# Two of three loads of experts' offsets into TensorE's registers moved into the loop over blocks (one Trainium2 core)

## The chip, the cores and the metric

The kernel runs on one core of one Trainium2 chip. The metric is device time in microseconds of one execution. Beside it the text uses one profiled execution, with its own time and its span on the core.

## The reference

Two transformer-like layers work on 2048 tokens of width 128 in float32. Each is modulated by a small vector: a layernorm, a mixer (a selective scan in layer 0, linear attention in layer 1), and behind a second layernorm a feed-forward part with 8 experts, of which each token uses the best 2. The change is in this last part only:

```python
logits = xt @ Wg.T
scores = softmax(logits)
w, idx = top_k(scores, 2);  w = w / (w.sum(-1) + 1e-20)
h = silu(einsum('td,ehd->teh', xt, W1)) * einsum('td,ehd->teh', xt, W3)   # width 352 in layer 0, 256 in layer 1
out = einsum('teh,edh->ted', h, W2)
y = einsum('te,ted->td', cw, out)
```

## The kernel before

Each engine has an instruction stream of its own, written out by hand; semaphores order them. `moe` is called once for each layer (`f0`, `f1`; the profile's rows leave the number out and print `_f`); the texts call the calls the first and the second expert stage.

A stage has three pieces. **Routing**, mostly on VectorE: it ranks the 2 x 2048 pairs of token and expert, sorts them by expert into NB = 39 blocks of 128 rows, and makes three small tables: `src` (which token each row of a block takes), `dest` (where its result goes), and `which_i` (for each block its expert's number times the width, as an offset into the weights). TensorE takes `which_i` into its registers with `values_load_multi_w_load_instructions`, three instructions of 13 values (L427 to L432, in the profile line L429), behind the semaphore `which_ready`.

**The loop over blocks.** For block b GpSimd gathers 128 rows of the normed tokens from HBM (`gather`, L539), six blocks ahead. TensorE transposes them (`turn`, L439; its wait on `gathered` is part of that instruction, the wait on `xt_ready` ahead of it is L438), VectorE copies them to SBUF (L651), TensorE multiplies them by the expert's W1 and W3 (`gate_up`, L446, with `ds(expert[b], width)` as the place in the weights), ScalarE and VectorE form the hidden rows (L504, L658), TensorE transposes these (`turn_hidden`, L454), ScalarE copies them (L511), TensorE multiplies them by W2 (`down`, L463), VectorE copies the result (L663), and GpSimd scatters it to HBM (L547).

TensorE's order is staggered: step i of its loop does `turn(i + 2)`, `gate_up(i + 1)`, `turn_hidden(i)`, `down(i - 1)`, behind `turn(0)`, `turn(1)`, `gate_up(0)`. GpSimd's is: gathers 0 to 5, then for each b a wait for result b, scatter b, gather b + 6.

**Combining.** When all scatters have landed, SP loads the rows back (L398), ScalarE and VectorE weigh and add them (L524, L680), TensorE transposes them (L482), and VectorE adds them to x (L684).

In the code the loads stand right ahead of the wait for the weights and of `turn(0)`.

Of the kernel before, what the change touches and what calls it, by code (L numbers as in the profile page):

```python
# [16 lines left out]
P = 128  # L17
# [10 lines left out]
NE = 8  # L28
NB = 2 * T // P + NE - 1
# [11 lines left out]
def build(nc, a, out):  # L41
    top = ExitStack()
    with top:
        def sb(name, shape, dt=F32, on=top, **kw):
            return on.enter_context(nc.sbuf_tensor(name, shape, dt, **kw))
# [10 lines left out]
        def bank(b, n=1):  # L56
            return PS[:, b * CH:(b + n) * CH]
# [247 lines left out]
        def moe(tag, layer, width, den_eps, with_bias, gate_col, w1, w3, w2, weights_loaded, n_weights,  # L305
# [5 lines left out]
            with ctx:  # L311
                KC = -(-width // P)
# [13 lines left out]
                count = sb(f"count_{tag}", [P, 4, NE], on=ctx)  # L326
# [12 lines left out]
                which_i = sb(f"which_i_{tag}", [P, NB], I32, on=ctx)  # L339
# [47 lines left out]
                @block.sync  # L387
                def _(sp):
                    for c in range(0 if given else NC):
                        sp.wait_ge(rows_ready, c + 1)  # L390
                        sp.dma_start(h_rows[c * CH:(c + 1) * CH].rearrange("(t p) d -> p t d", p=P),
                                     rows[:, c * TPC:(c + 1) * TPC, :]).then_inc(rows_stored, 16)
                    issue(sp, loads)
                    sp.wait_ge(scattered, 16 * NB)
                    for c in range(NC):
                        for k in range(2):
                            part = y_rows[k * T + c * CH:k * T + (c + 1) * CH]
                            sp.dma_start(yb[:, k, c * TPC:(c + 1) * TPC, :],  # L398
                                         part.rearrange("(t p) d -> p t d", p=P)).then_inc(y_loaded[c], 16)
                    if store is not None:  # L400
                        for c in range(NC):
                            tok = slice(c * CH, (c + 1) * CH)
                            sp.wait_ge(added, c + 1)
                            sp.dma_start(store[:, tok], x[:, tok]).then_inc(s_out, 16)
                        sp.wait_ge(s_out, 16 * NC)

                @block.tensor
                def _(pe):
                    for t in range(0 if given else NT):
                        mm = pe.transpose(PS[:, ROWS_BANK * CH + t * P:ROWS_BANK * CH + (t + 1) * P],  # L410
                                          h[:, t * P:(t + 1) * P], ident[:])
                        if t % TPC == TPC - 1:
                            mm.then_inc(rows_psum, 1)
                    pe.wait_ge(both_ready, 1)
                    pe.matmul(bank(RANK_BANK)[:, 0:NE * NT], before_less_one[:], both[:].rearrange("p e t -> p (e t)"),
                              start=True, stop=True, skip_group_check=True)
                    pe.matmul(bank(RANK_BANK)[:, NE * NT:2 * NE * NT], ones_bf[:], both[:].rearrange("p e t -> p (e t)"),
                              start=True, stop=True, skip_group_check=True).then_inc(ranked, 1)
                    pe.wait_ge(val_ready, 2)
                    for k in range(NK):  # L420
                        if k % 8 == 0:
                            pe.wait_ge(row_known, k // 8 + 1)
                        mm = pe.matmul(bank(BACK_BANK)[:, 0:2 * NB], in_row[:, k, :],
                                       val[:, k].rearrange("p v b -> p (v b)"), start=(k == 0), stop=(k == NK - 1))
                    mm.then_inc(inverse_psum, 1)
                    pe.wait_ge(which_ready, 1)
                    expert = []  # L427
                    for b in range(0, NB, NB // 3):
                        expert += nc.values_load_multi_w_load_instructions(  # L429
                            which_i[0:1, b:b + NB // 3], engines=[mybir.EngineType.PE], min_val=0,  # L430
                            max_val=(NE - 1) * KC * P,
                            skip_runtime_bounds_check_because="the least of a count and NE - 1, times KC * P")[1]  # L432
                    pe.wait_ge(weights_loaded, n_weights)

                    def turn(b):
                        pe.wait_ge(gathered[b % RX], 16 * (b // RX + 1))
                        if b >= 1:
                            pe.wait_ge(xt_ready, b)  # L438
                        pe.transpose(bank(XT_BANK)[:, 0:P], xb[:, b % RX, :], ident[:]).then_inc(xt_psum, 1)  # L439

                    def gate_up(b):
                        pe.wait_ge(xt_ready, b + 1)
                        if b >= RH:
                            pe.wait_ge(hid_ready, b - RH + 1)
                        for j, (w, done) in enumerate(((w1, gate_ready), (w3, up_ready))):
                            pe.matmul(bank(GU_BANK + b % RH * 2 + j)[:, 0:width], xt[:, b % RT, :],  # L446
                                      w[:, ds(expert[b], width)], start=True, stop=True).then_inc(done, 1)

                    def turn_hidden(b):
                        pe.wait_ge(hid_ready, b + 1)  # L450
                        if b >= RH:
                            pe.wait_ge(hidt_ready, b - RH + 1)
                        for k in range(KC):
                            mm = pe.transpose(bank(HT_BANK + b % RH)[:, k * P:(k + 1) * P],  # L454
                                              hid[:, b % RH, k * P:(k + 1) * P], ident[:])
                        mm.then_inc(hidt_psum, 1)

                    def down(b):
                        pe.wait_ge(hidt_ready, b + 1)
                        if b >= 1:  # L460
                            pe.wait_ge(ob_ready, b)
                        for k in range(KC):
                            mm = pe.matmul(bank(OUT_BANK)[:, 0:P],  # L463
                                           hidt[:, b % RH, k * P:(k + 1) * P], w2[:, ds(expert[b] + k * P, P)],
                                           start=(k == 0), stop=(k == KC - 1))
                        mm.then_inc(down_ready, 1)

                    turn(0)
                    turn(1)
                    gate_up(0)  # L470
                    for i in range(NB + 1):
                        if i + 2 < NB:
                            turn(i + 2)
                        if i + 1 < NB:
                            gate_up(i + 1)
                        if i < NB:
                            turn_hidden(i)
                        if i >= 1:
                            down(i - 1)
                    for t in range(NT):  # L480
                        pe.wait_ge(z_ready, t + 1)
                        mm = pe.transpose(PS[:, t * P:(t + 1) * P], z[:, t % RT, :], ident[:])  # L482
                        mm.then_inc(zt_psum, 1)
# [1381 lines left out]
```

## Time and profile before

| | us |
|---|---|
| three runs | 782.99, 784.73, 784.95 |
| median | 784.73 |
| profiled execution | 788.17 |
| its span on the core | 786.4 |

In that execution TensorE was granted a mean of 0.876 of its full clock. The first expert stage runs from some 305 to 463 us, its loop from 338 to 446; the second from 638 to the end, its loop from 664 to 768. "PE" in the rows is TensorE's array, "PEld" its loading of weights, "PEldq" its sequencer, "POOL" is GpSimd, "DVE" VectorE. An instruction that only sets registers or waits for a semaphore is not counted as busy; idling behind it is printed as "issue". The time of a DMA on GpSimd's rows is that of issuing it; its landing is told apart.

### The profile page before, as it was taken

Reading aid. Unit: us, or ns where it says so; the run is one execution under the profiler, and the core shown is the slowest. Engines: PE = TensorE matmul, PEld = TensorE weight load, DVE = VectorE, ACT = ScalarE, POOL = GpSimd, SP = SyncE. Lnnn points to the kernel's source line nnn. Section 1 sums busy time; section 2 is a strip of 40 time slices with the busy share of each in tenths; the row PEclk is TensorE's granted clock in tenths of the full one; section 3 lists DMA queues with packets and bytes.
Section 4 is the critical chain, followed back from the end, with each engine's and each line's share of the span. In section 5 each row is a group of like instructions: output and inputs, shape, how many; then the busy total and the mean of one; then the engine's idle time right before and its main releaser. Section 6 shows DMA issues by size and latency. Waiting matters only on the chain. (4 is left out here: it accounts for less than half of the span.)

```text
span 786.4 us, 8273 instructions
## 1 busy us (share of the span) xinstructions
PE 554.9 (71%) x2238; PEld 344.7 (44%) x2238; DVE 518.1 (66%) x836; ACT 344.4 (44%) x587; POOL 432.9 (55%) x346
## 2 busy tenths in 40 slices
PE   6781675777666778279998565999588823877772
PEld 3220221222222226156766433888357612666561
DVE  3576999999999963823333253999959645333333
ACT  4767543343443416223333245788643521322322
POOL 2162899897998961147777303886200002677760
PEclk9895699999999897579999957999799965999995
DMA  4000645334443407711111223100000010111115
GB/s 124 4 7 17 132 110 119 93 95 120 105 102 92 116 27 220 218 32 49 52 51 48 76 63 126 36 0 0 0 1 1 14 42 20 38 54 48 51 48 167
DMA packets 43976, 53.40 MB, mean 68 GB/s; under 512 B 6305, under 2 KB 28897, under 8 KB 43553
## 3 DMA queue, kind: packets, MB, share of 16 engines
q1 hardware_dynamic: 38944, 42.70, 20.0%
q0 software_dynamic: 4992, 10.23, 4.3%
q8 instruction: 19, 0.31, 0.2%
q14 instruction: 21, 0.16, 0.1%
HBM read 44.39 MB, written 8.52 MB: 67 GB/s over the span
## 5 line engine op out<-in xcount | busy, mean ns | idle before, releaser
L1079 PE MATMUL PS<-prod,ident 128*128 128x512 f32 x256 | 133.6, 652 | 38.7 <-POOL prod L1144 34.3
L1144 POOL TENSOR_TENSOR prod<-st,cs 128x1024 f32<-128x1024 f32 x64 | 149.1, 2357 | 17.3 <-DVE st L1183 17.3
L1183 DVE TENSOR_TENSOR_SCAN st<-PS,st,db 128x512 f32<-128x512 f32 x128 | 155.4, 1264 | 0.0
L1115 ACT ACTIVATE PS<-delta,a_neg 128x512 f32<-128x512 f32 x128 | 88.1, 691 | 118.8 <-DVE st L1183 115.1
L539 POOL DMA_INDIRECT xb_f<-h_rows_f,src_f x78 | 75.8, 971 | 60.5 <-DVE src_f L636 37.4
L547 POOL DMA_INDIRECT y_rows_f<-ob_f,dest_f x78 | 77.1, 988 | 47.8 <-DVE ob_f L663 29.5
L446 PE MATMUL PS<-expert_w,xt_f 128*128 x312 | 102.1, 451 | 0.0
L1079 PEld LDWEIGHTS PS<-prod,ident 128*128 128x128 f32 x256 | 49.6, 204 | 99.2 <-POOL prod L1144 53.2
L504 ACT ACTIVATE sg_f<-PS 128x352 f32<-128x352 f32 (+1 forms) x78 | 33.1, 424 | 119.8 <-PE PS L446 119.8
L658 DVE TENSOR_TENSOR hid_f<-sg_f,PS 128x352 f32<-128x352 f32 (+1 forms) x78 | 36.8, 471 | 70.0 <-PE PS L446 49.9
L446 PEld LDWEIGHTS PS<-expert_w,xt_f 128*128 128x128 f32 x312 | 55.6, 199 | 14.2 <-issue 1.2
L463 PE MATMUL PS<-expert_w,hidt_f 128*128 x390 | 57.0, 277 | 1.6 <-DVE ob_f L663 1.6
L1470 POOL TENSOR_TENSOR half<-sq 128x512 f32<-128x512 f32 x32 | 41.3, 1292 | 28.7 <-ACT sq L1433 27.8
L439 PE MATMUL PS<-ident,xb_f 128*128 128x128 f32 x78 | 25.4, 325 | 45.0 <-DMA xb_f<-h_rows_f,src_f 27.7
L1169 DVE TENSOR_TENSOR db<-u,PS 128x1024 f32<-128x1024 f32 x44 | 52.5, 1194 | 1.3 <-PE PS L1071 1.3
L463 PEld LDWEIGHTS PS<-expert_w,hidt_f 128*128 128x128 f32 x390 | 50.1, 193 | 2.3 <-issue 2.3
L529 POOL MEMSET cum_f<- 128x1 f32 x2 | 0.2, 100 | 91.8 <-POOLq L1524 77.0
L651 DVE COPY xt_f<-PS 128x128 f32<-128x128 f32 x78 | 22.5, 288 | 42.8 <-PE PS L439 42.6
L1132 POOL TENSOR_TENSOR db<-u,bb 128x1024 f32<-128x1024 f32 x20 | 47.3, 2364 | 0.0
L511 ACT ACTIVATE hidt_f<-PS 128x384 f32<-128x384 f32 (+1 forms) x78 | 34.1, 438 | 29.6 <-PE PS L454 29.6
L1071 PE MATMUL PS<-bc_split,sel 96*128 96x512 bf16 x44 | 18.8, 427 | 39.6 <-DVE db L1169 24.9
L663 DVE COPY ob_f<-PS 128x128 f32<-128x128 f32 x78 | 22.8, 292 | 27.4 <-PE PS L463 27.4
(272 smaller groups left out, 1021.3 us busy)
## 6 DMA issues: line engine op xcount, KB each, us to landing
cs<-bc_rows SPq DMA_DIRECT2D x64, 256.0 KB, 3.5
bb<-bc_rows SPq DMA_DIRECT2D x20, 256.0 KB, 4.2
yb_f<-y_rows_f SPq DMA_DIRECT2D x16, 256.0 KB, 5.0
expert_w<-in_w SPq DMA_DIRECT2D x2, 1408.0 KB, 8.0
expert_w<-in_w SPq DMA_DIRECT2D x4, 512.0 KB, 9.5
h_rows_f<-rows_f SPq DMA_DIRECT2D x8, 256.0 KB, 2.3
expert_w<-in_w SPq DMA_DIRECT2D x2, 1024.0 KB, 6.0
xb_f<-h_rows_f,src_f POOLq DMA_INDIRECT x78, 2.5
```

Source lines behind the costliest of these rows:

```text
L446: pe.matmul(bank(GU_BANK + b % RH * 2 + j)[:, 0:width], xt[:, b % RT, :], w[:, ds(expert[b], width)], start=True, stop=True).then_inc(done, 1)
L463: mm = pe.matmul(bank(OUT_BANK)[:, 0:P], hidt[:, b % RH, k * P:(k + 1) * P], w2[:, ds(expert[b] + k * P, P)], start=(k == 0), stop=(k == K ...
L539: pool.indirect_dma_start(xb[:, b % RX, :], None, h_rows, bass.IndirectOffsetOnAxis(ap=src[:, b:b + 1], axis=0)).then_inc(gathered[b % RX] ...
L547: pool.indirect_dma_start(y_rows, bass.IndirectOffsetOnAxis(ap=dest[:, b:b + 1], axis=0), ob[:, b, :], None).then_inc(scattered, 16)
L658: dve.tensor_tensor(hid[:, b % RH, 0:width], sg[:, b % RH, :], bank(GU_BANK + b % RH * 2 + 1)[:, 0:width], ALU.mult).then_inc(hid_ready, 1)
L1079: mm = pe.matmul(bank(Y_BANK + j), ident[:], prod[:, n % RP, j, :], start=(n == 0), stop=(n == NS - 1))
L1115: act.activation(bank(DA_BANK + (n % RA) * HV + j), delta[:, j, c * CH:(c + 1) * CH], ACT.Exp, scale=a_neg[:, j, n:n + 1]).then_inc(da_rea ...
L1132: pool.tensor_tensor(db[:, n % RB], u[:, :, c * CH:(c + 1) * CH], bb[:, g % RBB, :].unsqueeze(1).broadcast_to([P, HV, CH]), ALU.mult).then ...
L1144: pool.tensor_tensor(prod[:, n % RP], st[:, n], cs[:, n % RC, :].unsqueeze(1).broadcast_to([P, HV, CH]), ALU.mult).then_inc(prod_ready, 1)
L1169: dve.tensor_tensor(db[:, n % RB], u[:, :, c * CH:(c + 1) * CH], bank(B_BANK).unsqueeze(1).broadcast_to([P, HV, CH]), ALU.mult).then_inc(d ...
L1183: dve.tensor_tensor_scan(st[:, n, j, :], bank(DA_BANK + (n % RA) * HV + j), db[:, n % RB, j, :], initial=st[:, n, j, CH - 1:CH], op0=ALU.m ...
L1470: pool.tensor_tensor(half[:, s], sq[:, s, :, 0:DH // 2], sq[:, s, :, DH // 2:DH], ALU.add).then_inc(half_ready[s], 1)
```

## The change

The loads of 13 registers become a local function `offsets(k)`. The first is called where all three stood; the second at the start of step 6 of the loop (`PART // 2`), the third at the start of step 19. `expert` is filled as they come. It is the same in both stages.

```diff
                     expert = []
-                    for b in range(0, NB, NB // 3):
-                        expert += nc.values_load_multi_w_load_instructions(
-                            which_i[0:1, b:b + NB // 3], engines=[mybir.EngineType.PE], min_val=0,
+                    PART = NB // 3
+
+                    def offsets(k):
+
+                        expert.extend(nc.values_load_multi_w_load_instructions(
+                            which_i[0:1, k * PART:(k + 1) * PART], engines=[mybir.EngineType.PE], min_val=0,
                             max_val=(NE - 1) * KC * P,
-                            skip_runtime_bounds_check_because="the least of a count and NE - 1, times KC * P")[1]
+                            skip_runtime_bounds_check_because="the least of a count and NE - 1, times KC * P")[1])
+
+                    offsets(0)
                     pe.wait_ge(weights_loaded, n_weights)
...
                     gate_up(0)
                     for i in range(NB + 1):
+                        if i in (PART // 2, PART + PART // 2):
+                            offsets(i // PART + 1)
                         if i + 2 < NB:
                             turn(i + 2)
```

TensorE at the head of the first stage, before (a row is an instruction with its line, what it writes and reads, and the semaphores it waits for; TENSOR_LOAD is the load of 13 registers):

```order
L423 MATMUL PS<-val_f0,in_row_f0 128x78 x7
L429 TENSOR_LOAD which_i_f0 [waits which_ready_f0]
L429 TENSOR_LOAD which_i_f0 x2
L439 MATMUL PS<-ident,xb_f0 128x128 [waits gathered_f0_0,s_w0]
L439 MATMUL PS<-ident,xb_f0 128x128 [waits xt_ready_f0,gathered_f0_1]
```

The same place in the changed kernel, where the numbers of the lines that follow the loads are larger by 5:

```order
L423 MATMUL PS<-val_f0,in_row_f0 128x78 x7
L432 TENSOR_LOAD which_i_f0 [waits which_ready_f0]
L444 MATMUL PS<-ident,xb_f0 128x128 [waits gathered_f0_0,s_w0]
L444 MATMUL PS<-ident,xb_f0 128x128 [waits xt_ready_f0,gathered_f0_1]
L451 ISA [waits xt_ready_f0]
```

One load is left between the last product of the routing and turn 0. TensorE at the border of steps 5 and 6 of the first stage's loop, before:

```order
L463 MATMUL PS<-expert0_w2,hidt_f0 128x128
L463 ISA
L463 MATMUL PS<-expert0_w2,hidt_f0 128x128
L439 MATMUL PS<-ident,xb_f0 128x128 [waits xt_ready_f0,gathered_f0_0]
L446 ISA [waits hid_ready_f0,xt_ready_f0]
```

And in the changed kernel:

```order
L468 MATMUL PS<-expert0_w2,hidt_f0 128x128
L468 ISA
L468 MATMUL PS<-expert0_w2,hidt_f0 128x128
L432 TENSOR_LOAD which_i_f0
L444 MATMUL PS<-ident,xb_f0 128x128 [waits xt_ready_f0,gathered_f0_0]
L451 ISA [waits hid_ready_f0,xt_ready_f0]
```

The second load stands there between the last product of result 4 and turn 8. The third stands likewise ahead of turn 21, and both places are the same in the second stage. No other engine's stream differs.

## Rows read from the trace of the kernel before

**Rows 1.** The page: busy time, share and instructions of TensorE; the chain that ended last, by line.
```profile
PE 554.9 (71%) x2238; PEld 344.7 (44%) x2238; DVE 518.1 (66%) x836; ACT 344.4 (44%) x587; POOL 432.9 (55%) x346
...
POOL y_rows_f L547 4%; POOL xb_f L539 4%; DMA xb_f<-h_rows_f,src_f 1%; PE PS L446 1%; DMA yb_f<-y_rows_f 1%; DVE in_row_f L618 1%; PE PS L482 0%; PE PS L463 0%; DMA y_rows_f<-ob_f,dest_f 0%; PE PS L439 0%; PE PS L454 0%; DVE in_block_f L613 0%; DVE val_f L623 0%; SPq L398 0%; DVE z_f L680 0%
```

**Rows 2.** Chain in order of time, second expert stage: start, us, what.
```profile
658.19 2.59 DMA xb_f<-h_rows_f,src_f
660.78 3.76 issue
...
665.53 0.45 PE PS L439
...
672.25 0.27 issue
```

**Rows 3.** Timeline, head of the first stage: start, us, engine, line, [idle before <-releaser].
```profile
331.88 1.14 POOL L539 DMA_INDIRECT xb_f<-h_rows_f,src_f  x1 [18.52 <-DVE src_f L636]
...
333.33 0.95 POOL L539 DMA_INDIRECT xb_f<-h_rows_f,src_f  x1 [0.30 <-issue]
...
338.42 0.45 PE L439 MATMUL PS<-ident,xb_f 128*128 128x128 f32 x1 [8.21 <-issue]
...
339.42 0.45 PE L439 MATMUL PS<-ident,xb_f 128*128 128x128 f32 x1 [0.55 <-DVE xt_f L651]
```

**Rows 4.** Line L429, the register loads, first and then second stage: ns min/median/max, first and last start.
```profile
L429 PEldq TENSOR_LOAD <-which_i_f x3: 1301/3103/3111, 330.6 to 335.1; - x3
...
L429 PEldq TENSOR_LOAD <-which_i_f x3: 1107/3101/3102, 656.9 to 661.3; - x3
```

**Rows 5.** Groups of GpSimd, 673.8 to 759 us; landing of the gathers, first stage.
```profile
L547 POOL DMA_INDIRECT y_rows_f<-ob_f,dest_f x33 | 32.7, 990 | 11.6 <-issue 9.8 <-DVE ob_f L663 1.9
L539 POOL DMA_INDIRECT xb_f<-h_rows_f,src_f x33 | 32.1, 971 | 10.1 <-issue 10.1
...
DMA to landing us min/median/max: 2.4/2.5/4.1
```

**Rows 6.** Line L438 on TensorE's sequencer, ahead of turns 8 and 21, first then second stage.
```profile
L438 PEldq EVENT_SEMAPHORE  x1: 51/51/51, 354.6 to 354.6; - x1
...
L438 PEldq EVENT_SEMAPHORE  x1: 51/51/51, 389.5 to 389.5; - x1
...
L438 PEldq EVENT_SEMAPHORE  x1: 51/51/51, 680.9 to 680.9; - x1
...
L438 PEldq EVENT_SEMAPHORE  x1: 51/51/51, 713.1 to 713.1; - x1
```

**Rows 7.** Timeline around turns 8 and 21, first then second stage.
```profile
357.71 0.33 PE L439 MATMUL PS<-ident,xb_f 128*128 128x128 f32 x1 [1.51 <-DMA xb_f<-h_rows_f,src_f]
...
391.13 0.33 PE L439 MATMUL PS<-ident,xb_f 128*128 128x128 f32 x1
...
393.81 0.29 DVE L663 COPY ob_f<-PS 128x128 f32<-128x128 f32 x1 [0.42 <-PE PS L463]
...
394.92 0.99 POOL L547 DMA_INDIRECT y_rows_f<-ob_f,dest_f  x1 [0.30 <-issue]
...
681.85 0.27 PE L439 MATMUL PS<-ident,xb_f 128*128 128x128 f32 x1
...
683.70 0.29 DVE L663 COPY ob_f<-PS 128x128 f32<-128x128 f32 x1 [0.19 <-PE PS L463]
...
685.39 0.99 POOL L547 DMA_INDIRECT y_rows_f<-ob_f,dest_f  x1 [0.30 <-issue]
...
714.89 0.33 PE L439 MATMUL PS<-ident,xb_f 128*128 128x128 f32 x1 [0.62 <-DMA xb_f<-h_rows_f,src_f]
```

**Rows 8.** Windows: us, busy of PE, PEld, DVE, ACT, POOL, PEclk, DMA share, GB/s; TensorE at 721.
```profile
338.40:342.60 4.20, 3.63 (x8) 2.26 (x9) 0.81 (x3) 0.46 (x1) 0.89 (x1) 0.50 0.11 31
721.60:724.90 3.30, 3.30 (x12) 2.84 (x12) 0.71 (x2) 0.77 (x2) 1.73 (x2) 0.50 0.21 60
...
721.37 0.33 PE L439 MATMUL PS<-ident,xb_f 128*128 128x128 f32 x1 [1.89 <-DMA xb_f<-h_rows_f,src_f]
```

## The prediction

> **What bounds the kernel now.** I read the page first. No engine is full: TensorE is busy for 71% of the span, VectorE for 66%, GpSimd for 55% [rows 1]. So the chain that ended last comes next. Two lines of GpSimd lead it, L547 (4%) and L539 (4%), the scatter and the gather of the expert stages [rows 1]. Read in order of time, it shows a hole as well: in the second stage gather 0 starts at 658.19 and lands 2.59 us later, at 660.78; then comes "issue" for 3.76 us, until TensorE starts turn 0 at 664.54 [rows 2]. In the first stage gather 0 starts at 331.88 and TensorE starts turn 0 at 338.42, after 8.21 us of idling put down to "issue" [rows 3].
>
> The view of line L429 names what fills the hole. Each stage has three register loads on TensorE's sequencer, one behind the other: 1.301, 3.111 and 3.103 us from 330.6 on in the first stage; in the second 1.107 and two of 3.10 from 656.9 on [rows 4]. 330.6 + 7.5 us and the steps between them give 338.3, and turn 0 stands behind the third. Its data had landed some 4 us earlier (331.88 + 2.6 = 334.5).
>
> After the head, GpSimd sets the pace. In the second stage its 33 pairs of scatter and gather take 32.7 + 32.1 us, with 9.8 + 10.1 us of "issue" between them, and only 1.9 us of waiting for results [rows 5]. One pair is 0.99 + 0.30 + 0.97 + 0.30 = 2.57 us. TensorE is done with a block before and waits for gathers, as at 714.89 [rows 7]. So an earlier scatter 0 moves a whole stage forward, and a TensorE that is later inside the loop costs only what exceeds GpSimd's spare.
>
> **The change, part by part.** It adds and removes no instruction: of each stage's three loads of 13 registers, two are moved. Nothing moves on SP's or GpSimd's queues, and there is no new wait on a semaphore.
>
> (a) *The head.* The load that stays takes at most 1.3 us from 330.6, so it is done at 331.9. Turn 0 then waits for gather 0: 334.5 against 338.42, 3.9 us earlier. Not all of it passes on, as turn 1 needs gather 1, which starts at 333.33 [rows 3] and takes a median of 2.5 us to land [rows 5], thus 335.9 against 339.42: **3.5 us**. In the second stage turn 0 comes at 660.8, and gather 1 lands one gather and its gap later (0.97 + 0.30 [rows 5]), so turn 1 is at 662.05 against 665.53 [rows 2]: **3.5 us**. The gathers behind it follow every 1.3 us, faster than TensorE takes blocks, and bind nothing. Scatter 0 (672.52 in the second stage [rows 2]) comes 3.5 us earlier, since GpSimd has sent its six gathers long before. All that follows stands behind it in series. Sum of (a): **-7.0 us**.
>
> (b) *The load at block 6*, ahead of the wait for turn 8. What counts is when the sequencer gets there, and it is ahead of the array. In the first stage it had reached that wait (L438) at 354.6, while turn 8 ran at 357.71, held up by a late gather [rows 6, 7]. That is room for 3.1 us: a load is hidden whether it takes 1.3 or 3.1. Without the late gather (4.1 us to landing is the longest, 2.5 the median [rows 5]) the cover would be 1.6 us shorter, and still hold the 1.3. In the second stage it is 680.9 and 681.85 [rows 6, 7], room for 0.9. A load of 1.3 makes the turn 0.4 late, one of 3.1 makes it 2.2 late. Behind it hang the products, VectorE's copy of result 5 and scatter 5. The copy ended at 683.99 and scatter 5 started at 685.39 [rows 7]; at least 0.27 pass between the two [rows 2]: 1.1 us spare. So it costs 0 at the low end and 1.1 at the high end.
>
> (c) *The load at block 19*, ahead of turn 21. First stage: reached at 389.5, turn at 391.13, room for 1.6. Low end 0; the high end makes the turn 1.5 late, of which scatter 18 (394.92, its copy done at 394.10 [rows 7]) has 0.55 spare: 0.95. Second stage: 713.1 and 714.89, room for 1.8; the high end makes it 1.3 late, with 1.1 spare as at block 6: 0.2.
>
> What does a load cost that stands alone? The loop of this trace has none. The two with no load ahead of them took 1.301 and 1.107, the four behind another took 3.1 [rows 4]. The lone loads of the change are nearest to the first kind, and the durations fit a load that only has to be sent off, while the next one waits for it to be complete. I take 1.3: (b) and (c) cost 0. The other bound, 3.1 for each, gives 1.1 + 0.95 + 0.2 = 2.3 us. A gain there is excluded: the moved loads add time to the sequencer, if any.
>
> The Trainium skill ("Runtime: NRT & Kernel Launch", section "Instruction fetch mechanics") says that a register load takes about 200 ns per register even in bulk. By that each load would block for 2.6 us wherever it stands. The head would save the same 7.0 (330.6 + 2.6 is before 334.5), and (b) and (c) would cost 0.6 + 0.45 = 1.05 us instead of 0. The trace agrees on average (7.5 us for 39 registers, 0.19 each), not for the first load (1.3 us for 13).
>
> *The clock.* TensorE enters the stage at half speed, after idling: 0.50 granted (1.2 GHz) from 338.40 to 342.60 [rows 8]. I take it that the rise comes earlier with the work. If it stays where it is, 3.5 us more run at half speed in each stage and do the work of 1.75: up to 1.75 us of each 3.5 are lost.
>
> Sum: -7.0 + 0 = -7.0 us. The profiled execution took 788.17 us (its span is 786.4), so it would take 781.2; it is 3.4 us above the median of the runs, 784.73, and for that the forecast is **777.7 us**. About 0.3% (2.4 us) is what a measurement of this kernel can tell from no change.
>
> **Rivals.**
> 1. *A lone load blocks as long as a later one*, 2.6 to 3.1 us. For it: four of six took 3.1. Against: both first ones were short. It gives 784.73 - 7.0 + 1.05 = 778.8 to 784.73 - 7.0 + 2.3 = 780.0. The skill's figure is the lower of these.
> 2. *The clock eats part of the head.* For it: 4.2 us of work at half speed were needed before the rise [rows 8], and nothing says that it keeps step with a start 3.5 us earlier. At worst 784.73 - 7.0 + 3.5 = 781.2.
> 3. *A load waits until the array has run empty*, and then blocks for 3.1. Block 6 then costs 3.1 - 1.5 = 1.6 in the first stage (1.51 is idle there now) and 3.1 - 1.1 = 2.0 in the second, block 19 3.1 - 0.55 = 2.6 and 3.1 - 0.6 - 1.1 = 1.4 [rows 7]. That is 7.6 us, no change: 785.3. Against it: the sequencer passes L438 while the array still works.
> 4. *Slower: the drain of rival 3, and TensorE's clock falls behind it.* At 721.37, after a wait of 1.89 us, 0.50 was granted for 3.30 us or more [rows 8], which costs 1.65. Four falls on top of rival 3 make 7.6 + 6.6 = 14.2, so 791.9. It decides from the second fall on (7.6 + 3.3 is over 7.0 + 2.4). Against it: behind the wait of 1.51 turn 8 took 0.33, as turn 21 did without one, and not the 0.45 of half speed [rows 3, 7].
> 5. *Nothing is saved at the head*, because turn 0 waited for something else: 784.7. Against it: gather 0 had landed 4 us before, and turn 0 follows the end of the third load (338.3) at once [rows 3, 4].
>
> **How the numbers follow.** Forecast 0.60 (777.7); rival 1 0.20; rival 2 0.12; rivals 3 and 5 together 0.05 (785); rival 4 0.03 (791.9). Faster is 0.60 + 0.20 + 0.12 = 0.92, the same 0.05, slower 0.03. The range holds the forecast and rivals 1 and 2, and reaches 1.9 us below, as the shown runs are 2.0 us apart: 775.8 to 781.4.
>
> **What would show it.** Right: turn 0 at 334.5, 2.6 us behind the start of gather 0, its idling no longer "issue" but the gather; loads in the loop of 1.1 to 1.3 us; turn 21 of the first stage at 387.6; GpSimd's waits for results in the second stage still about 1.9 us; half speed in the first stage until about 339. Wrong: loads of 3.1 in the loop, GpSimd waiting for VectorE at scatters 5 or 18, TensorE idling over 1.5 us at turns 8 and 21 with 0.50 granted behind it, or a scatter 0 that is less than 3 us earlier.

## The result and the profile after

| | before | changed |
|---|---|---|
| median of 22 runs, us | 785.89 | 782.92 |
| lowest and highest | 782.99, 790.03 | 778.34, 787.79 |
| profiled execution (its span) | 788.17 (786.4) | 781.64 (779.8) |

The ratio is 0.9945, with a 95% interval of 0.9927 to 0.9963: 4.3 us faster, where 7.0 were forecast. (The medians are 3.0 us apart, a ratio of 0.9962; that is still inside the interval.) 782.92 us lies outside the range of 775.8 to 781.4. A second series of the same kernel, told below, gave less: 0.9973 (0.9949 to 0.9997), 2.1 us. Some 1.2 us of the distance between 777.7 and 782.92 is the level alone, as the median of before is 785.89 over 22 runs and was 784.73 over the three that the forecast started from.

The page of the changed kernel, its lines for the engines and for the chain by source line (both as in [rows 1]):

```profile
PE 556.2 (71%) x2238; PEld 345.7 (44%) x2238; DVE 518.0 (66%) x836; ACT 344.4 (44%) x587; POOL 432.3 (55%) x346
POOL y_rows_f L554 3%; POOL xb_f L546 3%; DMA xb_f<-h_rows_f,src_f 2%; PE PS L451 1%; DMA yb_f<-y_rows_f 1%; DVE in_row_f L625 1%; PE PS L468 1%; PE PS L489 0%; PE PS L459 0%; PE PS L444 0%; DMA y_rows_f<-ob_f,dest_f 0%; DVE ob_f L670 0%; DVE in_block_f L620 0%; ACT z_f L531 0%; DVE val_f L630 0%
```

No engine has an instruction more or less than before, and no busy time differs by more than 1.3 us: the work is the same and only waits have moved. The hole at the head of a stage is gone. The chain in order of time, second stage (columns as in [rows 2]):

```profile
655.02 1.02 POOL xb_f L546
656.04 0.30 issue
656.35 2.40 DMA xb_f<-h_rows_f,src_f
658.74 0.04 issue
658.79 0.48 PE PS L444
```

Where 3.76 us of "issue" stood behind the landing [rows 2], 0.04 us is left. The timeline of the first stage's head, of the changed kernel, GpSimd and TensorE (columns as in [rows 3]):

```profile
331.91 1.14 POOL L546 DMA_INDIRECT xb_f<-h_rows_f,src_f  x1 [18.52 <-DVE src_f L643]
...
334.70 0.45 PE L444 MATMUL PS<-ident,xb_f 128*128 128x128 f32 x1 [4.46 <-DMA xb_f<-h_rows_f,src_f]
335.84 0.48 PE L444 MATMUL PS<-ident,xb_f 128*128 128x128 f32 x1 [0.69 <-DMA xb_f<-h_rows_f,src_f]
...
343.59 1.00 POOL L554 DMA_INDIRECT y_rows_f<-ob_f,dest_f  x1 [4.30 <-DVE ob_f L670]
```

Turn 0 comes 3.7 us earlier and is released by the gather, no longer by "issue"; scatter 0 comes at 343.59 instead of 347.05. So the head gives back what was forecast for it. TensorE's clock rises earlier as well, at some 339.4 us, where it was 342.7 before (columns as in [rows 8]):

```profile
334.70:339.30 4.60, 3.90 (x9) 2.26 (x10) 1.09 (x4) 0.46 (x1) 3.67 (x4) 0.50 0.19 57
339.50:344.00 4.50, 4.50 (x25) 3.31 (x25) 1.75 (x6) 2.18 (x5) 0.41 (x1) 1.00 0.04 15
```

What was not forecast is the length of the loads inside the loop. The view of the loads' line, here L432, for the head and the loop of the first stage, then of the second (columns as in [rows 4]):

```profile
L432 PEldq TENSOR_LOAD <-which_i_f x1: 1297/1297/1297, 330.6 to 330.6; - x1
...
L432 PEldq TENSOR_LOAD <-which_i_f x2: 3117/3173/3229, 351.2 to 385.6; - x2
...
L432 PEldq TENSOR_LOAD <-which_i_f x1: 1105/1105/1105, 653.8 to 653.8; - x1
...
L432 PEldq TENSOR_LOAD <-which_i_f x2: 3172/3190/3207, 674.4 to 708.6; - x2
```

The four in the loop take 3.1 to 3.2 us each, as they had at the head, and not 1.3. What that does in the first stage, at turns 8 and 21 and the scatters behind them, and in the second stage at turn 21:

```profile
354.45 0.30 PE L444 MATMUL PS<-ident,xb_f 128*128 128x128 f32 x1 [1.72 <-issue]
...
357.73 0.98 POOL L554 DMA_INDIRECT y_rows_f<-ob_f,dest_f  x1 [1.58 <-DVE ob_f L670]
...
389.02 0.30 PE L444 MATMUL PS<-ident,xb_f 128*128 128x128 f32 x1 [1.71 <-issue]
...
392.29 0.98 POOL L554 DMA_INDIRECT y_rows_f<-ob_f,dest_f  x1 [1.53 <-DVE ob_f L670]
...
711.94 0.30 PE L444 MATMUL PS<-ident,xb_f 128*128 128x128 f32 x1 [2.16 <-issue]
```

The load starts about 1 us after the turn ahead of it (in the second stage turn 20 is at 707.79 and the load at 708.6), the array runs empty behind it, and it idles for 1.7 to 2.2 us before the next turn. The load does not wait until the array is empty, as rival 3 had it: at block 6 of the first stage it starts at 351.2, and the array idles only from 354.45 - 1.72 = 352.73. The first number in brackets at a scatter is 0.30 when GpSimd paces itself [rows 5], so scatters 5 and 18 of the first stage wait 1.28 and 1.23 us longer than that.

At block 6 of the second stage TensorE's clock falls as well. Windows of the changed kernel (columns as in [rows 8]), then its timeline there:

```profile
663.70:673.80 10.10, 7.01 (x45) 5.94 (x43) 3.70 (x12) 3.10 (x9) 6.19 (x7) 1.00 0.11 34
673.90:677.20 3.30, 3.05 (x10) 2.30 (x9) 0.91 (x3) 0.77 (x2) 1.55 (x2) 0.50 0.19 60
677.40:700.00 22.60, 17.26 (x101) 14.45 (x102) 8.63 (x27) 6.89 (x18) 16.61 (x17) 1.00 0.15 47
```

```profile
673.52 0.33 PE L444 MATMUL PS<-ident,xb_f 128*128 128x128 f32 x1 [1.94 <-DMA xb_f<-h_rows_f,src_f]
673.72 1.96 PE L451 MATMUL PS<-expert_w,xt_f 128*128 x4
...
677.79 0.30 PE L444 MATMUL PS<-ident,xb_f 128*128 128x128 f32 x1 [0.84 <-issue]
678.01 1.13 PE L451 MATMUL PS<-expert_w,xt_f 128*128 x4
...
677.56 0.99 POOL L554 DMA_INDIRECT y_rows_f<-ob_f,dest_f  x1 [1.81 <-DVE ob_f L670]
...
680.41 0.98 POOL L554 DMA_INDIRECT y_rows_f<-ob_f,dest_f  x1 [0.59 <-DVE ob_f L670]
```

The number behind the five busy times is the granted clock: 0.50 for 3.3 us, and four products of the experts' weights then take 1.96 us instead of 1.13. In this one execution the fall stands behind a wait of 1.94 us for gather 7, ahead of the load. Three traces below have a fall behind the load at this place. A like fall, 411.0 to 414.5 in the first stage, stands behind a wait of 1.88 us for a gather, and no load is near.

### The profile page after: what moved, and what is told of

It is laid out like the page before. It is cut to its first block and busy times, and to the rows that moved or that the text cites. A ratio compares the mean times of both kernels' runs of the same rounds, so it can differ in the third digit from the quotient of the medians.

```text
span 779.8 us, 8273 instructions
## 1 busy us (share of the span) xinstructions
PE 556.2 (71%) x2238; PEld 345.7 (44%) x2238; DVE 518.0 (66%) x836; ACT 344.4 (44%) x587; POOL 432.3 (55%) x346
```

## The experiments

Two questions were open: why a load in the loop takes 3.1 us or more, and whether such loads are what keeps the change 2.7 us or more short of the 7.0 forecast, as they should have cost 2.3 at most. Differences between kernels are given as differences of their ratios to before, times 786 us. Loads of [a:b] are loads of the offsets a to b - 1.

### Only the first part is loaded; the others are loaded twice

The head alone, against the changed kernel:

```diff
                     offsets(0)
+                    expert += [(b * NE // NB) * KC * P for b in range(PART, NB)]
...
-                        if i in (PART // 2, PART + PART // 2):
-                            offsets(i // PART + 1)
```

> Leaves out the two loads in the loop: the offsets of blocks 13 to 38 are constants of the program (an equal share of blocks for each expert), so the results of these blocks are other ones, on the same shapes. Theory A (the head saves 3.5 us in each stage in every execution, and the loads in the loop take back what the whole change lacks): 7.0 us faster than before, ratio 0.991, and 2 to 3 us faster than the change. Theory B (the clock, or late gathers that move, eat part of the head's saving and the loads in the loop cost nothing): like the change, ratio 0.9945, 4.3 us faster than before. In the trace of both: turn 0 some 2.8 us behind the start of gather 0.

And the kernel before, its three loads at the head left where they are, with two more in the loop:

```diff
+                        if i in (6, 19):
+                            lo = 13 if i == 6 else 26
+                            again = nc.values_load_multi_w_load_instructions(
+                                which_i[0:1, lo:lo + 13], engines=[mybir.EngineType.PE], min_val=0,
...
+                            expert[lo + 1:lo + 13] = again[1:]
```

> The kernel before with all three loads at the head and two more loads of 13 registers in each stage, at blocks 6 and 19, as in the change. Theory A: slower than before by what the loads in the loop cost, 2 to 3 us (1.003 to 1.004), each load 3.1 to 3.2 us long, GpSimd waiting for results at scatter 5 and 18. Theory B: no change against before, 1.000.

Measured: the head alone has a ratio of 0.9893 (0.9860 to 0.9926), 8.4 us faster; the added loads 1.0063 (1.0031 to 1.0095), 5.0 us slower. The four added loads take 3.232, 3.223, 3.222 and 3.172 us. So the head is worth its 7.0 us within the interval, and the loads in the loop cost about 5 us by themselves (2.4 to 7.5), at the middle of that over twice my high bound. Some of it may not be theirs: in the one trace with the added loads half speed lasts until 348.4, 6.8 us behind turn 0 and not 4.3 as before, and scatter 0 of the first stage comes 1.3 us later behind gather 0 (16.49 us for 15.17), ahead of any added load. In the kernel with the head alone TensorE also has fewer register operations, since a constant needs none; the kernel cut at 16, below, has all of them and is as fast. -8.4 + 5.0 = -3.4 us lies between the two series of the change.

### Small loads, spread out

The changed kernel in 13 loads of 3 offsets, two at the head and one every third block:

```diff
-                    PART = NB // 3
+                    PART = 3
...
                     offsets(0)
+                    offsets(1)
...
-                        if i in (PART // 2, PART + PART // 2):
-                            offsets(i // PART + 1)
+                        if i % 3 == 0 and 3 * (i // 3 + 2) < NB:
+                            offsets(i // 3 + 2)
```

> The change with 13 loads of 3 registers in place of 3 loads of 13: two ahead of block 0, one at every third block. If a load costs by the register (0.24 us), each takes 0.7 us and is hidden in the 0.9 us or more by which the sequencer is ahead: 7 us faster than before, 0.991. If a load has a fixed price of 1 us or more, the 22 loads in the two loops cost as much as the change's four or more: 0.9945 or slower, up to 1.000.

Measured: 0.9884 (0.9853 to 0.9916), 9.1 us faster than before and 4.8 us ahead of the change. Its 26 loads:

```profile
L432 PEldq TENSOR_LOAD <-which_i_f x26: 764/768/963, 332.1 to 732.5; - x26
```

The 13 loads of a stage take 10 us in all, more than the three of before (7.5), and cost nothing that can be seen: each is shorter than the lead of 0.9 to 1.8 us that TensorE's sequencer has over the array [rows 6, 7]. GpSimd's waits for results in the loop of the first stage, from scatter 1 to gather 38: of the changed kernel (us in total, times, longest), then of this one. In the second stage this one has none at all.

```profile
POOL y_rows_f L554 <- DVE ob_f L670: 6.4, 3, 3.2
```

```profile
POOL y_rows_f L555 <- DVE ob_f L671: 0.3, 1, 0.3
```

### Are loads long because GpSimd issues DMAs beside them?

All loads of the loop, and the second and third at the head, run while GpSimd issues gathers or scatters; the first ones ran before it began. To part the two, the kernel before got its three loads ahead of the routing products, with `which_i` made earlier, by GpSimd:

```diff
+                    pool.wait_ge(chain, 17)
+                    pool.tensor_tensor(ended[:], f_block[:].unsqueeze(2).broadcast_to([P, NB, NE]),
+                                       count[:, 2, :].unsqueeze(1).broadcast_to([P, NB, NE]),
+                                       ALU.subtract).then_inc(which_step, 1)
...
+                    pool.tensor_scalar(which_i[:].unsqueeze(2), ended[:, :, 0:1], float(NE - 1), float(KC * P),
+                                       ALU.min, ALU.mult).then_inc(which_ready, 1)
```

> All three loads back together, but ahead of the routing's last products, where TensorE waits 8.6 us for VectorE; the table of offsets is made by GpSimd (six small operations behind the counts) in place of VectorE, so that it is ready by then. It tells two explanations of the short first load apart. By the first (a load is long while GpSimd issues its DMAs, short otherwise) all three take 1.1 to 1.3 us here, 3.9 in all. By the second (a load is long when another load or other work of the sequencer lies ahead, short right behind a wait) they take 1.2, 3.1, 3.1. Time: both holes are gone and nothing is in the loop, 7.0 us faster than before (0.991), 0.5 more if all stays hidden; about 1 us per stage less if the loads end after the routing's data is ready.

Measured: 0.9993 (0.9968 to 1.0017), no difference. The loads of the first stage, now on L423, and the last step of GpSimd that makes their table, with what TensorE does behind them:

```profile
L423 PEldq TENSOR_LOAD <-which_i_f x3: 1299/3103/3114, 325.7 to 330.2; - x3
```

```profile
324.11 1.56 POOL L543 TENSOR_SCALAR which_i_f<-ended_f 128x39 int32<-128x39 f32 x1
337.44 1.22 POOL L553 DMA_INDIRECT xb_f<-h_rows_f,src_f  x1 [11.77 <-DVE src_f L645]
...
333.52 2.24 PE L431 MATMUL PS<-val_f,in_row_f 128*128 128x78 bf16 x32 [14.56 <-issue]
```

GpSimd issues nothing from 325.7 to 337.4, and the pattern of one short and two long is the same: this theory falls. The edit gains nothing since GpSimd has the table ready only at 325.7; the loads end at 333.4 and now hold up the routing products, and with them gather 0, which is 5.6 us later than before.

### Is it the load's place in the row, or its place in the table?

The three loads of before, still at the head, in the order second, first, third (one execution only), and the same three cut as 16, 16 and 7:

```diff
-                    for b in range(0, NB, NB // 3):
-                        expert += nc.values_load_multi_w_load_instructions(
+                    for b in (NB // 3, 0, 2 * (NB // 3)):
+                        expert[b:b + NB // 3] = nc.values_load_multi_w_load_instructions(
```

```diff
-                    for b in range(0, NB, NB // 3):
+                    for b in range(0, NB, 16):
...
-                            which_i[0:1, b:b + NB // 3], engines=[mybir.EngineType.PE], min_val=0,
+                            which_i[0:1, b:min(b + 16, NB)], engines=[mybir.EngineType.PE], min_val=0,
```

> The kernel before with the three loads of 13 in another order: the second part of the table first, then the first part, then the third. Theory S: 3.1, 1.1 to 1.3, 3.1 us. Theory W: 1.3, 3.1, 3.1 as before.

> The kernel before, all three loads at the head, but cut as 16, 16 and 7 registers in place of 13, 13 and 13, so that each starts at a multiple of 64 bytes in the table. Theory S (where a load starts sets its price: one that starts at such a place is short): each takes 1.1 to 1.5 us, all three end near 334.5 and 660.8, where gather 0 lands, and the kernel is 6 to 7 us faster than before (0.991 to 0.992) with nothing in the loop. Theory W (the load right behind a wait on a semaphore is short, or the first of a row): the first takes 1.3 to 1.6, the second 3.8, the third 1.7; 6.9 us in place of 7.5, so under 1 us faster (0.999).

The loads of the first in its first stage, the one that now comes first, then the two behind it:

```profile
L429 PEldq TENSOR_LOAD <-which_i_f x1: 3287/3287/3287, 331.2 to 331.2; - x1
...
L429 PEldq TENSOR_LOAD <-which_i_f x2: 1123/2112/3102, 334.5 to 335.7; - x2
```

And those of the second, first and second stage:

```profile
L429 PEldq TENSOR_LOAD <-which_i_f x3: 1076/1112/1288, 330.3 to 332.8; - x3
...
L429 PEldq TENSOR_LOAD <-which_i_f x3: 1068/1102/1108, 649.6 to 652.0; - x3
```

The load that stands first takes 3.3 us when it is that of [13:26], and the one of [0:13] takes 1.1 in the middle. It is where a load starts in the table, not where it stands in the program. Cut as 16, 16, 7 the same 39 offsets take 3.5 us instead of 7.5. With no load moved, that kernel measured 0.9925 (0.9901 to 0.9949), 5.9 us faster than before. The change, run again beside it on one chip, gave 0.9973 (below), 3.8 us less; from the first series of the change, 0.9945, the 5.9 us cannot be told apart.

### The change, cut at 16

The changed kernel with its three loads where they are, but cut as 16, 16 and 7, and beside it the changed kernel once more:

```diff
-                    PART = NB // 3
+                    PART = 16
...
-                            which_i[0:1, k * PART:(k + 1) * PART], engines=[mybir.EngineType.PE], min_val=0,
+                            which_i[0:1, k * PART:min((k + 1) * PART, NB)], engines=[mybir.EngineType.PE], min_val=0,
...
-                        if i in (PART // 2, PART + PART // 2):
+                        if i in (6, 19):
```

> The change with parts of 16, 16 and 7 registers, at the same places (head, block 6, block 19). Theory S: the loads in the loop take 1.1 to 1.5 us, are hidden, and the kernel is 7 us or more faster than before (0.989 to 0.991), as with small loads. Theory W: they take 3.9 and 1.7 us, and the time is that of the change, 0.9945.

> The change itself, beside the others on one chip. Both theories: 0.993 to 0.996 of before, loads in the loop of 3.1 to 3.2 us.

Measured: cut at 16 0.9892 (0.9869 to 0.9914), 8.5 us faster than before; the change again 0.9973 (0.9949 to 0.9997). The loads in the loop take 1.118, 1.077, 1.191 and 1.062 us against 3.129, 3.151, 3.222 and 3.196. Between the two kernels lie 6.4 us here, 4.2 by the first series of the change. So the price of loads of 3.1 in place of 1.1 is 4 to 6 us, and with the short ones the time is that of the head alone (8.4). Where it goes in the second trace of the change, second stage: TensorE at turns 7 and 8, the windows around turn 8, and scatter 5.

```profile
671.06 0.33 PE L444 MATMUL PS<-ident,xb_f 128*128 128x128 f32 x1 [1.45 <-DMA xb_f<-h_rows_f,src_f]
...
675.35 0.45 PE L444 MATMUL PS<-ident,xb_f 128*128 128x128 f32 x1 [2.30 <-issue]
675.58 2.05 PE L451 MATMUL PS<-expert_w,xt_f 128*128 x4
...
669.00:675.00 6.00, 2.59 (x17) 2.01 (x15) 1.72 (x5) 1.15 (x3) 4.78 (x5) 1.00 0.19 55
675.20:678.40 3.20, 3.06 (x10) 2.56 (x11) 0.71 (x2) 0.69 (x2) 0.97 (x1) 0.50 0.13 41
...
679.40 0.99 POOL L554 DMA_INDIRECT y_rows_f<-ob_f,dest_f  x1 [3.05 <-DVE ob_f L670]
```

Here the fall stands behind the load: the array idles for 2.30 us, ended by "issue", 0.50 is granted from 675.2 to 678.4, and GpSimd waits for 3.05 - 0.30 = 2.75 us at scatter 5. The array had also idled for 1.45 us at turn 7, for gather 7. In the kernel cut at 16 that wait is there too (1.55 us), but turn 8 idles for 0.27 us, the clock stays at 1.00, and no scatter there waits.

### Which of the four places is dear?

The kernel cut at 16, with the cuts given by a table, so that a part starts off a multiple of 16 at chosen places only:

```diff
-                    PART = 16
+                    BOUNDS = (0, 13, 26, 39) if layer == 0 else (0, 16, 32, 39)
...
-                            which_i[0:1, k * PART:min((k + 1) * PART, NB)], engines=[mybir.EngineType.PE], min_val=0,
+                            which_i[0:1, BOUNDS[k]:BOUNDS[k + 1]], engines=[mybir.EngineType.PE], min_val=0,
```

The first kernel is that one, with long loads in the first stage; the second has the two tuples exchanged; the third `(0, 19, 32, 39)` in both stages, which makes only the load at block 6 long (and the one at the head 0.7 us longer, still done before gather 0 lands); the fourth `(0, 16, 26, 39)`, only that at block 19.

> The change with its own cut (13, 13, 13) in the first stage and that of 16, 16, 7 in the second, so only the first stage has long loads in its loop. With short loads everywhere the ratio was 0.9892, with long ones everywhere 0.9945 and 0.9973, so the four long loads cost some 5 us together. Theory P (a long load costs what exceeds the sequencer's lead and GpSimd's spare, and where the array idles behind it at block 6 of the second stage, half speed on top): the first stage's share is the small one, 1.5 us, ratio 0.991. Theory Q (each of the four costs the same): 2.6 us, 0.9925.

> The other way round: short loads in the first stage, long ones in the second. Theory P: 3 to 4 us of the 5, ratio 0.993 to 0.994, with 0.50 granted around block 6 of the second stage. Theory Q: 2.6 us, 0.9925.

> Cut 19, 13, 7: the load at block 6 starts at no multiple of 64 bytes and is long, that at block 19 is short, in both stages. Theory P: the cost of block 6 alone, 0.2 in the first stage and 2 to 3 in the second: 0.992 to 0.993. Theory Q: 2.6 us, 0.9925. By the theory of the start's place the loads take 1.3 to 1.7, 3.1, 1.1 us.

> Cut 16, 10, 13: short at block 6, long at block 19. Theory P: 1.3 us in the first stage and 0.4 in the second, 0.991 to 0.9915. Theory Q: 2.6 us, 0.9925. The loads should take 1.3, 1.0, 3.1 us.

| long loads at | ratio (95%) | against cut at 16 |
|---|---|---|
| blocks 6, 19 of the first stage | 0.9915 (0.9881 to 0.9948) | +1.8 us |
| blocks 6, 19 of the second stage | 0.9945 (0.9921 to 0.9970) | +4.2 us |
| block 6 of both | 0.9954 (0.9931 to 0.9977) | +4.9 us |
| block 19 of both | 0.9907 (0.9882 to 0.9933) | +1.2 us |

The last column takes 0.9892 from the series before, on another chip, with its own interval of 1.8 us to either side. The pairs sum to 6.0 and 6.1 us, within what the two series of the change give for all four, 4.2 to 6.4. +1.8 and +1.2 alone are within their intervals of nothing, and first against second stage is not told apart either; block 6 against block 19 is (0.0047, where the two intervals together allow 0.0035), so the four places do not all cost the same. The 4.9 us is more than the 2.2 to 3.2 that were expected; in the trace of that kernel two more falls of the clock stand behind gathers, at 696.2 and 740.6 us, with waits of 0.93 and 0.99 us at scatters 12 and 29. The traces point the same way. TensorE and GpSimd at block 6 of the second stage, with block 6 long in both:

```profile
675.98 0.45 PE L444 MATMUL PS<-ident,xb_f 128*128 128x128 f32 x1 [2.31 <-issue]
...
680.01 0.98 POOL L554 DMA_INDIRECT y_rows_f<-ob_f,dest_f  x1 [3.27 <-DVE ob_f L670]
```

And with the long loads in the first stage only:

```profile
672.14 0.33 PE L444 MATMUL PS<-ident,xb_f 128*128 128x128 f32 x1 [1.91 <-DMA xb_f<-h_rows_f,src_f]
...
676.16 0.98 POOL L554 DMA_INDIRECT y_rows_f<-ob_f,dest_f  x1 [1.75 <-DVE ob_f L670]
```

With long loads in the second stage only, the turn idles for 2.27 us and the scatter's bracket is 3.26. So in three of the five traces with a long load at this place, the load's idling of 2.3 us is followed by half speed, and GpSimd waits 2.75 to 2.97 us more. In the other two (the change's own profile and the added loads) the clock had fallen just ahead of it, behind a wait of 1.9 us for gather 7. The last two rows show that a late gather does this without any long load. A fall at this place is in all five traces with a long load there, and in one of the nine without.

The load's idling does not bring the fall everywhere. In the three traces with the fall behind the load the array had idled for gather 7 just ahead as well, at turn 7, for 1.45, 1.64 and 1.68 us; where no long load followed, such a wait (1.40 to 1.68 us at turn 7 in five traces) had no fall behind it. At block 19 of the second stage the turn ahead of the load idles for 0.5 to 0.7 us only, and the long load makes the array idle for 2.16 to 2.23 us in five traces. A fall stands behind it in one of them, that of the added loads:

```profile
720.53 0.45 PE L439 MATMUL PS<-ident,xb_f 128*128 128x128 f32 x1 [2.18 <-issue]
```

So a long load without such a wait ahead of it can bring the fall, and mostly did not. In the first stage the long loads' idling is 1.58 to 1.82 us, and no fall stands behind any.

## Why the prediction was right and wrong

**The direction and the head: right.** The load that stays takes 1.297 and 1.105 us, turn 0 is at 334.70 (forecast 334.5) and is released by gather 0, and turn 1 is at 335.84 (335.9). From the start of gather 0 to that of scatter 0 the times were 15.17 and 14.33 us in the two stages and are now 11.68 and 10.76, in the second trace of the change 11.74 and 10.95: 3.5 saved in each, as term (a) had it. Turn 21 of the first stage, forecast at 387.6, is at 389.02, behind its load. Done alone, the head gives 8.4 us with an interval of some 2.6 to either side, which holds 7.0. Rival 5 is refuted. So is rival 2: the clock rises 3.3 us earlier, and the saving is whole. That the profiled execution took 781.64 us where 781.2 were forecast for it is luck: of its 6.6 us (786.4 - 779.8 by the spans) the loops, from gather 0 to the last scatter, give 4.6, and the other 2 lie where the change does nothing.

**The step that failed: the length of a lone load, "I take 1.3".** I read the two short loads of [rows 4] as short because no load stood ahead of them. What the rows held as well was that these two were the loads of [0:13]. The runs part the two readings: a load of [0:13] takes 1.1 us behind a long one, and that of [13:26] takes 3.3 as the first and 3.1 to 3.2 alone in the loop. From it followed the zeros of terms (b) and (c), which were wrong in all four places. Rival 1, 2.6 to 3.1 us for a lone load, was the right case for this step and had 0.20.

**The high end seems too low as well.** For loads of 3.1 I had 0 + 1.1 + 0.95 + 0.2 = 2.3 us. The first series of the change alone does not contradict that: 7.0 - 2.3 = 4.7 us lies within its 2.9 to 5.7. The second series (0.2 to 4.0), the added loads (5.0, at least 2.4) and the two kernels side by side (6.4) do. What the scatters at the four places wait beyond GpSimd's own 0.30:

| place | high end | before | changed, first trace | changed, second trace |
|---|---|---|---|---|
| first stage, block 6 (scatter 5) | 0 | 1.03 | 1.28 | 1.22 |
| first stage, block 19 (scatter 18) | 0.95 | 0 | 1.23 | 1.28 |
| second stage, block 6 (scatters 4 and 5) | 1.1 | 0 | 1.51 + 0.29 | 2.75 |
| second stage, block 19 (scatter 18) | 0.2 | 0 | 0.38 | 0.31 |

Against before the second trace adds 0.2 + 1.3 + 2.75 + 0.3 = 4.5 us, and against the short loads the two series gave 4.2 and 6.4. Three of the four places are near their bounds. At block 6 of the first stage that is not for the reason of term (b), where the late gather of [rows 7] was to cover the load: gather 8 landed 2.5 us after its start in both traces of the change, not 4.1 as before, and a wait for the load stands in the place of the wait for the gather. The size that was off is that at block 6 of the second stage. There rival 4's fall of the clock, without the drain of rival 3, came in: 1.1 us for the late turn by my own sum, and 1.65 for a fall of the clock [rows 8], make 2.75; three traces show 2.75, 2.96 and 2.97. I had used that price only for four falls at once, with a chance of 0.03, and never as what a single long load may add. Not all of it is the load's: in the change's own profile the fall stands ahead of the load, and the load then adds 0.29 us. Counted so, that trace has 0.25 + 1.23 + 0.29 + 0.38 = 2.2 us for the loads, which is within my 2.3.

**The balance by traces.** Summed over scatters 1 to 33 of both stages, these waits beyond 0.30 are 5.1 us before, 8.1 and 7.8 in the two traces of the change, and 4.4 in the one cut at 16. With 7.0 saved at the heads that gives -4.0, -4.3 and -7.7 us; measured were -4.3, -2.1 (0.2 to 4.0 by its interval) and -8.5. For four other kernels the same count is off by some 3 us or more: it gives -11.3 us for the head alone (waits of 0.8; measured -8.4), -12.1 for the loads of 3 (none; -9.1), -9.4 for the loads at the head cut at 16 (2.7; -5.9) and +1.9 for the added loads (7.0; +5.0). For the four kernels with long loads at chosen places it is off by 0.4 to 2.4. So one trace shows where time goes, but not how much of it a series will show, and the near fit of the first three is in part luck. The first stage's waits of before at scatters 12, 19, 26 and 33 are absent in the second trace because the gathers of blocks 15, 22, 29 and 36 land within 2.9 us there, not 3.6 to 4.0 as before. A fall of the clock behind a gather, with no load near, costs 2.95 us at scatter 26 of the first trace and 2.26 at scatter 29 of the second stage in the second.

**The rule of the Trainium skill** ("Runtime: NRT & Kernel Launch", section "Instruction fetch mechanics") puts a register load at about 200 ns per register. The loads that start off a multiple of 16 agree nearly: 3.1 to 3.3 us for 13, thus 0.24 to 0.25 each. Those that start on one do not: 1.12 us for 16 is 0.07 each. By that rule the sum would have been 1.05 us instead of 0 for terms (b) and (c), closer than mine to what was measured.

**What stays open.** Why the change measured -4.3 us in one series and -2.1 in the other: their intervals overlap, so they may be the same. Which share of the falls at block 6 of the second stage a long load brings is counted from fourteen traces only. And the idle time just ahead doesn't decide alone: behind the long load at block 19 of the second stage of the change the array idles for 2.16 us, and the products behind it take 1.13 us, at full speed; for gather 15 it idles for 2.28 us, with no fall either. Whether the idling for gather 7 ahead of the load is what tells block 6 from block 19 was not tried.

## What to carry to other kernels

When a trace shows equal instructions of two lengths, list everything in which the short ones differ, the address they read among it, before you take their place in the program for the cause; here one execution with the order changed would have told. Keep a register load inside a running loop near or below its sequencer's lead over the engine (here 0.9 to 1.8 us; where one of 1.19 us met a lead of 0.9, the array idled for 0.27 us and no scatter waited): cut it at multiples of 16 words of the table, or into loads of 3, which made both kernels faster than the change, at 777.6 and 777.7 us against 786. And price a hole in TensorE's work with what may follow it, a stretch at half speed, at each place by itself.

## What the runs showed of the hardware

- A load of 7 to 16 registers that starts at byte 0, 64 or 128 of the table takes 1.06 to 1.13 us, with few exceptions (1.19 and 1.24 once each; some 1.29 for the first of the first stage), whether it fetches 7, 10, 13 or 16. One of 19 registers from byte 0 takes 2.02 and 1.82. One of 13 that starts at byte 52, 76 or 104 takes 3.1 to 3.3, and one of 3 at any multiple of 12 bytes 0.77 (0.96 for the first). It is not that a load crosses a multiple of 64 bytes: that of 13 from byte 76 crosses none and is long. These fit some 1.1 us for 16 registers taken together, and 0.24 us for each taken singly. Both are estimates from these durations. Whether a start at a multiple of 16 or 32 bytes would do was not tried, nor does a trace tell where in SBUF the table itself starts.
- TensorE was granted 0.50 of its clock, 1.2 GHz, for 3.2 to 3.5 us in seventeen places of the loops where it had had 1.00 until then, each behind an idle time of 1.78 to 2.61 us. Behind twelve others of 1.79 to 2.28 us it kept 1.00, and behind all shorter ones.
- Some gathers land 3.5 to 4.2 us after their start instead of 2.5 (4.6 once), and the first stage's waits of before at every seventh scatter (5, 12, 19, 26, 33) stand behind them. In the trace of before, a transfer of 16 KB on the queue that fetches TensorE's instructions lies beside each such gather (355.6, 374.1, 392.7, 411.2 and 430.0 us in the first stage). In the kernel with loads of 3 such transfers are there too, but in the first stage no gather takes over 3.1 us, and GpSimd waits behind none; the traces don't say why. Whether the fetch delays the gather, and whether its time can be chosen, was not tried.
